# Causal masks of two row-max banks moved to TensorE, with a narrower one-hot matrix

### What is the reference?

```python
scores = jnp.einsum('bqhd,bkhd->bhqk', xq, xk) * scale
causal = jnp.tril(jnp.ones((T, T), dtype=bool))
scores = jnp.where(causal[None, None], scores, NEG_INF)
probs = jax.nn.softmax(scores.astype(jnp.float32), axis=-1).astype(xq.dtype)
out = jnp.einsum('bhqk,bkhd->bqhd', probs, xv).reshape(B, T, C) @ wo.T
```

### Which lines change?

A new table names three of the nine groups of maxima whose masks TensorE adds: the group of two 256-wide blocks, and two groups of a 384-wide and a 128-wide block; each is done for two heads, so that six banks in each step are concerned. For each such bank there are two further bf16 matmuls, each with a stationary mask of 128 columns and a one-hot matrix of 2 x 64 columns moved. VectorE then uses plain reduces there, and for the two 256-wide blocks one reduce over both. For the transposed scores the operands swap: the mask is the stationary one, and each of the two matmuls moves 64 columns, where before they moved 64 and 128. The mask matmuls come after all parts of a bank, the two rings' by turns.

```diff
--- before.py
+++ after.py
@@ -63,12 +63,15 @@
 EVENTS = len(MAX_UNITS)
 
 
-MAX_BESIDE = (((3, 0),), ((1, 0), (5, 1)), ((4, 0),), ((5, 0),), ((0, 0), (6, 1)), ((7, 1),), ((2, 0), (4, 1)),
+MAX_BESIDE = (((3, 0),), ((1, 0), (5, 1)), ((4, 0),), ((5, 0),), ((6, 1), (0, 0)), ((7, 1),), ((2, 0), (4, 1)),
               ((7, 0),), ((6, 0),))
+
+EQUAL_UNITS = ((1, 0), (5, 1))
+TENSOR_MASKED = (EQUAL_UNITS, ((6, 1), (0, 0)), ((2, 0), (4, 1)))
 
 TURN_AT = 4
 FIRST_TURN_AT = 3
-MASKS_MADE = 3 + 1 + 2 * 4
+MASKS_MADE = 3 + 1 + 2 * (2 + 3)
 MAX_BANKS = 4
 
 
@@ -203,9 +206,13 @@
         neg_max = fixed("neg_max", [P, 2, QB])
         m_parts = fixed("m_parts", [P, 32], F32R)
         m_turn = [fixed(f"m_turn{r}", [P, 32]) for r in range(2)]
-        pick = fixed("pick", [P, 2, P], BF16)
+        pick = fixed("pick", [P, 2, HALF_P], BF16)
         later = fixed("later", [P, BLK], BF16)
-        hide_q = fixed("hide_q", [P, HALF_P + P], BF16)
+
+        hide = fixed("hide", [P, 5 * HALF_P], BF16)
+
+        later_keys = (hide[:, HALF_P:3 * HALF_P], hide[:, 0:2 * HALF_P])
+        sooner_queries = (hide[:, 3 * HALF_P:5 * HALF_P], hide[:, 2 * HALF_P:4 * HALF_P])
         SUMS = HEADS * SEQ // P
         sums = recip[0][:, 0:SUMS]
         TOP = 224 * 1024 - 64
@@ -663,7 +670,7 @@
 
             make(nc.gpsimd.memset(pick[:], 0.0))
             make(nc.gpsimd.memset(later[:], 0.0))
-            make(nc.gpsimd.memset(hide_q[:], 0.0))
+            make(nc.gpsimd.memset(hide[:], 0.0))
             pool.wait_ge(small_made, 3)
 
             make(nc.gpsimd.affine_select(
@@ -677,14 +684,17 @@
                 for part in range(2):
                     make(nc.gpsimd.affine_select(
                         out=pick[own, part, :], in_=pick[own, part, :], compare_op=ALU.not_equal, fill=1.0,
-                        base=part * HALF_P, pattern=[[-1, P]], channel_multiplier=1))
+                        base=0, pattern=[[-1, HALF_P]], channel_multiplier=1))
 
                 make(nc.gpsimd.affine_select(
-                    out=hide_q[own, 0:HALF_P], in_=hide_q[own, 0:HALF_P], compare_op=ALU.is_ge, fill=MASKED,
-                    base=0, pattern=[[1, HALF_P]], channel_multiplier=-1))
+                    out=hide[own, HALF_P:2 * HALF_P], in_=hide[own, HALF_P:2 * HALF_P], compare_op=ALU.is_ge,
+                    fill=MASKED, base=0, pattern=[[-1, HALF_P]], channel_multiplier=1))
+                make(nc.gpsimd.memset(hide[own, 2 * HALF_P:3 * HALF_P], MASKED))
+
                 make(nc.gpsimd.affine_select(
-                    out=hide_q[own, HALF_P:], in_=hide_q[own, HALF_P:], compare_op=ALU.is_ge, fill=MASKED,
-                    base=-HALF_P, pattern=[[1, P]], channel_multiplier=-1))
+                    out=hide[own, 3 * HALF_P:4 * HALF_P], in_=hide[own, 3 * HALF_P:4 * HALF_P], compare_op=ALU.is_ge,
+                    fill=MASKED, base=0, pattern=[[1, HALF_P]], channel_multiplier=-1))
+
             def values_of(t, j):
                 at_least(pool, pv_done, (t - 1) * PV_STEP)
                 src = v_sb[:, bass.ds(t, 1), :, :]
@@ -1047,9 +1057,18 @@
                 src = max_ps[(done - taken_by(LEAD_STEPS)) % MAX_BANKS]
                 own = row_max[t % 2]
                 dve.wait_ge(max_scores, done + 1)
-                for k, (qb, c) in enumerate(MAX_BESIDE[n // 2]):
+                units = MAX_BESIDE[n // 2]
+                if units == EQUAL_UNITS and units in TENSOR_MASKED:
+                    places = row_max[t % 2][:].rearrange("p c h q -> p (c h q)")
+                    first, second = (c * 2 * QB + h * QB + qb for qb, c in units)
+                    nc.vector.tensor_reduce(places[:, first:second + 1:second - first],
+                                            src.rearrange("p (k n) -> p k n", k=2), AX.X, ALU.max)\
+                        .then_inc(max_taken, 1)
+                    return
+                for k, (qb, c) in enumerate(units):
                     at, w = max_columns(n // 2, k), max_width(qb, c)
-                    ins = maximum_of(src[:, at:at + w], w, c == qb // 4, own[:, c, h, qb:qb + 1])
+                    ins = maximum_of(src[:, at:at + w], w, c == qb // 4 and units not in TENSOR_MASKED,
+                                     own[:, c, h, qb:qb + 1])
                 ins.then_inc(max_taken, 1)
 
             for tb in range(NBLK - 2):
@@ -1373,17 +1392,31 @@
                     pe.wait_ge(max_taken, taken_by(t) + n + 1 - MAX_BANKS)
                 rows = slice(h * HALF_P, h * HALF_P + DATA)
                 (qb, c), at = MAX_BESIDE[n // 2][k], max_columns(n // 2, k)
-                w = max_width(qb, c)
+                w, masked = max_width(qb, c), MAX_BESIDE[n // 2] in TENSOR_MASKED
                 mm = nc.tensor.matmul(to[:, at:at + w], q_st[s][rows, qb * P:(qb + 1) * P],
-                                      k_st[s][rows, c * BLK:c * BLK + w], start=True, stop=True)
-                if at + w == BLK:
+                                      k_st[s][rows, c * BLK:c * BLK + w], start=k == 0 or not masked, stop=not masked)
+                if at + w == BLK and not masked:
                     mm.then_inc(max_scores, 1)
 
+            def hide_keys(t, n, half):
+
+                h, units = 1 - n % 2, MAX_BESIDE[n // 2]
+                to = max_ps[((t - LEAD_STEPS) * UNITS + n) % MAX_BANKS]
+                rows, end = slice(h * HALF_P, (h + 1) * HALF_P), max_width(*units[0])
+                w, at = BLK - end, BLK - end - P + half * HALF_P
+                both = to.rearrange("p (a n) -> p a n", n=w)[:, end // w - 1:end // w + 1, at:at + HALF_P]
+                mm = nc.tensor.matmul(both, sooner_queries[half][rows, :], pick[rows, :, :],
+                                      start=False, stop=half == 1)
+                if half == 1:
+                    mm.then_inc(max_scores, 1)
+
             def st_scores_of(t, j, own, heads, maxima=False):
 
                 s, unit = j % SLOTS, ST_UNITS[own]
+                cuts = [part for part, (kb, q0, _) in enumerate(unit) if kb == q0]
+                beside = MAX_BESIDE[own] if maxima else ()
                 for part, (kb, q0, blocks) in enumerate(unit):
-                    at, cut, last = at_columns(unit, part), kb == q0, part == len(unit) - 1
+                    at, last = at_columns(unit, part), part == len(unit) - 1
                     to = {h: scores_bank(t, 2 * own + h)[:, at:at + blocks * P] for h in heads}
                     if part == 0:
 
@@ -1393,21 +1426,24 @@
                     for h in heads:
                         rows = slice(h * HALF_P, h * HALF_P + STACK)
                         mm = nc.tensor.matmul(to[h], k_st[s][rows, kb * P:(kb + 1) * P],
-                                              q_st[s][rows, q0 * P:(q0 + blocks) * P], start=True, stop=not cut)
-                        if last and not cut:
+                                              q_st[s][rows, q0 * P:(q0 + blocks) * P],
+                                              start=part == 0, stop=last and not cuts)
+                        if last and not cuts:
                             mm.then_inc(st_scores, 1)
-                    if maxima:
-                        for k in range(part, len(MAX_BESIDE[own]) if last else part + 1):
-                            max_scores_beside(t + 2, 2 * own + heads[0], k)
-                    if cut:
-                        for half, (cols, of) in enumerate(((slice(0, HALF_P), slice(0, HALF_P)),
-                                                           (slice(0, P), slice(HALF_P, HALF_P + P)))):
-                            for h in heads:
-                                rows = slice(h * HALF_P, (h + 1) * HALF_P)
-                                mm = nc.tensor.matmul(to[h][:, cols], pick[rows, half, :], hide_q[rows, of],
-                                                      start=False, stop=half == 1)
-                                if last and half == 1:
-                                    mm.then_inc(st_scores, 1)
+                    for k in range(part, len(beside) if last else min(part + 1, len(beside))):
+                        max_scores_beside(t + 2, 2 * own + heads[0], k)
+                for half in range(2):
+                    for part in cuts:
+                        at = at_columns(unit, part) + half * HALF_P
+                        for h in heads:
+                            rows = slice(h * HALF_P, (h + 1) * HALF_P)
+                            mm = nc.tensor.matmul(scores_bank(t, 2 * own + h)[:, at:at + HALF_P],
+                                                  later_keys[half][rows, :], pick[rows, 0, :],
+                                                  start=False, stop=half == 1)
+                            if half == 1:
+                                mm.then_inc(st_scores, 1)
+                    if beside in TENSOR_MASKED:
+                        hide_keys(t + 2, 2 * own + heads[0], half)
 
             def values(t, j, group):
```

### What did one profiled run look like?

The page is one execution under the profiler, slowest core; times in us unless marked ns, Lnnn a source line. Parts: engine busy times, 40 slices in busy tenths (PEclk is TensorE's granted clock), DMA queues, the critical chain, the costliest instruction groups (busy, mean ns, idle before and its releaser), DMA issues.

```text
span 1071.8 us, 22628 instructions
## 1 busy us (share of the span) xinstructions
PE 1048.3 (98%) x8224; PEld 782.0 (73%) x8224; DVE 769.9 (72%) x1987; ACT 503.7 (47%) x917; POOL 130.7 (12%) x231
## 2 busy tenths in 40 slices
PE   6999999999999999999999999999999999999996
PEld 5787666666666666666658888878887888878885
DVE  5667779999999999999735656475655756554444
ACT  5131128888888887888664322323132231322220
POOL 2541321000100003013110010000100001000001
PEclk9999999999999999999999999999999999999998
DMA  7776576667644466455142000120001200001001
GB/s 242 256 251 181 164 198 156 151 153 171 158 90 82 84 142 169 98 120 123 22 158 79 20 1 1 60 84 15 1 19 42 88 11 0 1 1 40 0 0 39
DMA packets 60314, 98.24 MB, mean 92 GB/s; under 512 B 9536, under 2 KB 26432, under 8 KB 60224
## 3 DMA queue, kind: packets, MB, share of 16 engines
q1 hardware_dynamic: 60224, 97.02, 33.9%
HBM read 58.46 MB, written 38.01 MB: 90 GB/s over the span
## 4 chain that ended last, share of the span: by engine, by line
PE 94%; DVE 4%; ACT 1%; issue 1%; DMA 1%; SPq 0%; POOLq 0%; POOL 0%; DVEq 0%; ACTq 0%
PE psum L1318 57%; PE psum L1432 15%; PE psum L1395 12%; PE psum L1377 6%; PE psum L1407 3%; PE psum L1361 1%; PE psum L1538 1%; DMA x_raw<-xT 1%; DVE res L1215 1%; DVE x_lo L979 0%; ACT probs L871 0%; DVE psum L1027 0%; DVE stats L1143 0%; DVE res L1305 0%; DVE row_max L1029 0%
## 5 line engine op out<-in xcount | busy, mean ns | idle before, releaser
L871 ACT ACTIVATE probs<-psum 128x512 f32<-128x512 f32 x576 | 302.8, 599 | 66.9 <-PE psum L1407 32.6
L1027 DVE CUSTOM_DVE_ANT_0 psum<-psum,later 128x128 f32<-128x128 f32 (+3 forms) x512 | 234.2, 521 | 16.1 <-PE psum L1361 12.9
L1395 PE MATMUL psum<-q_st,k_st 50*128 50x512 f32 (+3 forms) x768 | 219.8, 386 | 2.1 <-ACT probs L871 1.1
L1377 PE MATMUL psum<-k_st,q_st 48*128 48x512 f32 (+1 forms) x720 | 201.4, 389 | 0.0
L1395 PEld LDWEIGHTS psum<-q_st,k_st 50*128 50x128 f32 x768 | 124.4, 186 | 76.1 <-ACT probs L871 71.1
L1432 PE MATMUL psum<-probs,v_pair 128*32 128x256 f32 (+1 forms) x2816 | 177.8, 347 | 0.4 <-DVE row_max L1029 0.4
L1198 DVE TENSOR_TENSOR hid<-psum,hid 128x512 f32<-128x512 f32 x56 | 38.6, 690 | 152.7 <-PE psum L1318 152.5
L1029 DVE TENSOR_REDUCE row_max<-psum 128x1 f32<-128x512 f32 x240 | 147.5, 674 | 0.0
L929 ACT ACTIVATE hid<-psum 128x512 f32<-128x512 f32 x56 | 33.5, 598 | 208.0 <-PE psum L1318 190.1
L1407 PE MATMUL psum<-hide_q,pick 64*128 64x64 bf16 (+1 forms) x1024 | 121.1, 209 | 0.0
L1377 PEld LDWEIGHTS psum<-k_st,q_st 48*128 48x128 f32 x720 | 110.6, 186 | 1.3 <-DVE row_max L1027 1.2
(11 more groups left out here) (122 smaller groups left out, 1635.2 us busy)
## 6 DMA issues: line engine op xcount, KB each, us to landing
qk_parts<-rot_hi SPq DMA_DIRECT2D x32, 512.0 KB, 5.2
q_st<-qk_parts SPq DMA_DIRECT2D x64, 192.0 KB, 5.2
k_st<-qk_parts SPq DMA_DIRECT2D x64, 192.0 KB, 5.8
qk_parts<-rot_lo SPq DMA_DIRECT2D x16, 512.0 KB, 5.9
attn_raw<-o_sb SPq DMA_DIRECT2D x64, 128.0 KB, 2.5
q_st<-m_turn SPq DMA_DIRECT2D x256, 2.0 KB
res<-x SPq DMA_DIRECT2D x4, 1024.0 KB, 6.2
recip<-sum_recip SPq DMA_DIRECT2D x16, 256.0 KB
```

What stands on the lines that cost most here:

```text
L871: nc.scalar.activation(probs[:, n, :], scores_bank(t, n) if isinstance(t, int) else st_ps[n % ST_RING], ACT.Exp, scale=SCALE)\
L1027: return nc.vector.tensor_tensor_reduce(src, src, later[:, BLK - w:], 1.0, 2 * MASKED, ALU.add, ALU.max, to)
L1377: mm = nc.tensor.matmul(to[:, at:at + w], q_st[s][rows, qb * P:(qb + 1) * P], k_st[s][rows, c * BLK:c * BLK + w], start=True, stop=True)
L1395: mm = nc.tensor.matmul(to[h], k_st[s][rows, kb * P:(kb + 1) * P], q_st[s][rows, q0 * P:(q0 + blocks) * P], start=True, stop=not cut)
```

### How long did it take before?

| quantity | value |
|---|---|
| median of three runs | 1075.28 us (1074.57 to 1075.89) |
| profiled execution | 1073.6 us, span 1071.8 us |
| PE, DVE, ACT busy over the span | 98%, 72%, 47% |
| L1377, L1395, L1432 matmuls | x720, x768, x2816 |
| L1407 mask matmuls, mean | x1024, 209 ns |
| L1027 custom maxima | x512 |

### Faster or slower?

The kernel needs nearly the same time, 0.27% more.

| quantity | before | after |
|---|---|---|
| median of eight runs | 1074.93 us (1073.70 to 1076.84) | 1078.11 us (1077.29 to 1078.74) |
| ratio | | 1.0027, 95% interval 1.0016 to 1.0038 |
| span of the profiled execution | 1071.8 us | 1077.0 us |
| first matmul of the transposed scores to last copy of an attention output | 406.86 us (156.04 to 562.90) | 410.67 us (157.46 to 568.13) |
| one undisturbed step, mean | 12.17 us | 12.36 us |

The kernel is 3.2 us slower. The profiled pair differs by 5.2 us, of which 1.42 us lie before the first of these matmuls (156.04 against 157.46). The attention itself is 3.8 us longer, and this agrees with the interval of the ratio, 1.7 to 4.1 us.

The account below looks back on a forecast made before the run. The prediction took TensorE as the bound of the steps computing maxima: 0.22 + 0.22 - 0.15 = 0.29 us a step, 8.7 us over 30 steps, 1075.3 + 8.7 = 1084 us, with 1064 to 1096 us in 8 cases of 10.

Parts of the forecast that it names:

- TensorE is the bound, VectorE just keeps up: In the 30 attention steps computing maxima, both look full (40.00 and 39.83 of 40 us); TensorE was taken to pace.
- The sign I had gone by: TensorE's score matmuls for the maxima wait for VectorE's release of a bank only 1.2 us in 320.
- The two banks beside unmasked scores pay in full, 0.22 us a step; the four others half, 0.22 us: On TensorE, two new mask matmuls cost 0.11 us beside the 256-wide blocks, 0.055 us in four other pairs, where they can overlap.
- its price from two stretches: Two mask matmuls cost about 0.11 us: three score pairs take 1.22 us all masked, 1.00 us with one masked.
- The shorter mask matmuls give back a third of what they might, 0.15 us a step: On TensorE, 12 pairs move 64 columns fewer, up to 0.036 us each, 0.44 us a step; a third was taken.
- The relief of VectorE is off the path: One reduce replacing custom operations beside the 256-wide blocks saves VectorE at most 0.60 us a step, without shortening the step.
- Thirty steps at the same price: Each of the 30 attention steps computing maxima was charged the same 0.29 us, 8.7 us in all.
- The strongest way to the other side: VectorE paces the steps: up to 0.60 us a step, 18 us, off, down to 1057 us; chance of over 0.2% faster 0.30.

### Why the direction was right and the size was wrong

The forecast was 8.7 us slower (1084 us, with 1064 to 1096 us as range); measured were 3.2 us (1078.1 us). The main cause of the outcome: the twelve new mask matmuls of a step, two on each of six banks, lie on TensorE, which paces the steps, and cost about 0.44 us a step. With these masks left out, and with all else of the change kept, the kernel took 1064.9 us against 1078.1 us with them: 13.2 us (12.6 us by the two ratios to the kernel before). The rest of the change gives back most of that, so that 3.2 us are left.

- **"TensorE is the bound, VectorE just keeps up": right, but read from a sign that does not show it.** With VectorE relieved (the masks left out) and TensorE untouched, the kernel took 1073.1 us against 1074.4 us, and a step stayed at 12.17 us. With the new masks on TensorE and VectorE's work left as it was, it took 1078.5 us, within 0.4 us of the change. The margin was thin: with TensorE's part made shorter alone, VectorE paced at 12.02 us a step. The sign I had gone by, that TensorE waited for VectorE only 1.2 us in 320, four times, was 1.3 us, four times, in that kernel, where VectorE is the bound. That it pointed the right way was luck.
- **"The two banks beside unmasked scores pay in full, 0.22 us a step; the four others half, 0.22 us": right in sum.** Measured by leaving the masks out: 0.19 us in the one stretch of scores (between two groups of the values' matmuls) that holds the first kind, 0.26 us in the two that hold the second, some 0.44 us together by the whole step (11.92 to 12.36 us). That is 0.19/4 = 48 ns for each of the first kind and 0.26/8 = 32 ns for each of the second, which alternate between the two row halves with other masks. The forecast had its price from two stretches that differ in more than masks, so that it came this near is in part luck. The Trainium skill, in "TensorE: Matmul & The Clock Gate", section "Back-to-back issue gap", gives N/2.4 + 2.5 ns for the gap of an isolated matmul at the full clock; for the 128 columns moved that makes an estimate of 56 ns. The same section of the Trainium skill says that this is too little for a stream of weight loads and matmuls of that size, measured there at about 81 ns each. The 48 ns, at a granted clock of 1.00, lie below both, so that neither is the price of a mask matmul here. The same page of the Trainium skill, section "The mechanism", says that weight loads overlap with running matmuls only in other row groups; the cheaper second kind agrees with it, but the two kinds also lie in different stretches, and no run here varied the row halves alone.
- **"The shorter mask matmuls give back a third of what they might, 0.15 us a step": this is the step that failed.** They and their new place gave back 0.25 us a step (12.17 to 11.92 us, with the new masks left out). I priced only the 64 columns fewer, and counted 12 pairs of score matmuls, where 16 of a step's 18 carry masks (1024 mask matmuls in 32 steps are 32 a step, two for each pair that has any); a third would have been 0.20 us with 16. And in the stretches with masks on banks of one part alone, where only the operands and columns differ, the saving was 0.01 to 0.03 us, while each of the two stretches that begin with a bank of two parts became 0.08 to 0.09 us shorter. There the masks stood between the two parts before, and come after both now. That the place is what saves there is not shown: no run moved the masks without swapping their operands, the second part's start flag changed too, and the stretch whose second and third banks have two parts saved only 0.03 us. The net of a step was so 0.19 us in place of 0.29 us.
- **"The relief of VectorE is off the path": nearly.** I took the 1.2 us of waits for VectorE only as a sign that it keeps up, and put the relief at nothing. The four waits all lie in the steps in which VectorE also takes a reciprocal of 0.54 us. There it was late, and the step took up to 12.47 us. With the relief these steps are as long as the others; that is worth 1.1 us by the trace, 1.3 us by the run with the relief alone, and still 0.6 us where TensorE carries the new masks.
- **"Thirty steps at the same price": the end gains.** The last two steps compute no maxima; they have the shorter masks without the new ones. The stretch from within the last step with maxima to the values' matmuls of the last step of all became 0.44 us shorter (35.05 to 34.61 us between the same matmuls).

The sum by the trace: 28 intervals of 0.19 us make 5.3 us, less 1.1 us for the steps with the reciprocal, less 0.44 us at the end, 3.8 us; measured 3.2 us with an interval of 1.7 to 4.1 us. Of the 5.5 us by which the forecast was too high, the larger give-back makes 2.8 us (0.10 us in 28 intervals), the steps with the reciprocal and the end 1.5 us.

The strongest way to the other side, VectorE as the true pacer with up to 18 us to gain, did not hold: its work fell by some 2.5 us in 40 and the step grew.

### What carries over to other kernels?

Two engines that are both shown full are not both the bound, and a short list of waits between them does not tell which one is: here it was 1.2 us with TensorE pacing and 1.3 us with VectorE pacing. Relieving one of them alone tells whether that one paces (1.3 us of 1074 for VectorE: it did not). Work moved to the engine that paces costs its full price. Price the parts of a change one by one and look for the part that pays: here the swapped operands and the later place of the masks alone took the kernel from 1074.4 to 1070.0 us, and the moved masks cost more than that. Here four short waits were steps of another kind, worth 1.1 us: it pays to look where such waits lie before they are set aside.

### What did the runs show of the hardware that I had not expected?

- Small bf16 mask matmuls, all moving 128 columns, did not cost the same: 48 ns each in the stretch where two follow one another in one row half, 32 ns in the two stretches where they alternate with other small ones in the other half. That the row halves make the difference is not shown.
- Where short mask matmuls stood between two parts of a bank at the beginning of a stretch of scores, putting them behind both parts, with their operands swapped, went with a stretch 0.08 to 0.09 us shorter, of 1.79 us. In the stretch where such banks come second and third it was 0.03 us.
- VectorE could be driven with no idle time at all, 40.00 of 40 us, for a step of 12.02 us; from 39.83 of 40 us busy at 12.17 us a step one would have read 12.12 us. Some 0.1 us a step of the busy time that was shown was thus not needed for the same operations.
